# Routed experts computed once over rows sorted by expert, with a block's weights copied by VectorE

**Trace summary.** One profiled execution on the slowest core, in us unless ns is written; L12 is line 12 of the kernel. 1 busy time (PEld: TensorE's weight loads), 2 busy tenths in 40 slices (PEclk: granted clock), 3 DMA queues, 4 the chain that ended last, 5 costly groups with the idle time before them and its releaser, 6 DMA issues. The chain is left out here.

```text
span 3282.6 us, 47070 instructions
## 1 busy us (share of the span) xinstructions
PE 3133.6 (95%) x17568; PEld 1709.1 (52%) x17568; DVE 2269.5 (69%) x4227; ACT 1817.0 (55%) x2635; POOL 648.7 (20%) x1206
## 2 busy tenths in 40 slices
PE   6999989999999999999999999999999999999999
PEld 4545433278645453337864544334786454433487
DVE  6855688666685578856678457885667845798455
ACT  3565656753456665674355566566434656656632
POOL 0221010024122201012412120101341311110033
PEclk9999999999999999999999999999999999999999
DMA  3322022023131202111312120220232212021023
GB/s 138 50 34 46 1 33 37 11 66 113 32 58 30 41 1 39 30 35 61 111 35 45 24 40 1 41 38 26 75 97 43 40 23 38 12 38 30 11 86 98
DMA packets 124680, 148.57 MB, mean 45 GB/s; under 512 B 31576, under 2 KB 82112, under 8 KB 124172
## 3 DMA queue, kind: packets, MB, share of 16 engines
q1 hardware_dynamic: 124452, 145.56, 20.4%
HBM read 75.04 MB, written 4.46 MB: 24 GB/s over the span
## 5 line engine op out<-in xcount | busy, mean ns | idle before, releaser
L807 DVE TENSOR_REDUCE small<-psum 128x1 f32<-128x512 f32 (+6 forms) x1856 | 1127.8, 656 | 208.6 <-PE psum L657 188.5
L767 ACT ACTIVATE work<-psum 128x1024 f32<-128x1024 f32 (+5 forms) x1024 | 917.0, 935 | 409.5 <-PE psum L687 308.4
L657 PE MATMUL psum<-work 96*128 96x512 bf16 (+4 forms) x2688 | 645.2, 309 | 32.2 <-DVE small L807 17.2
L1984 PE MATMUL psum<-rounded_work 128*128 128x512 f32 x2592 | 594.8, 391 | 3.4 <-issue 3.4
L687 PE MATMUL psum<-work 99*128 99x512 bf16 (+4 forms) x2048 | 562.6, 358 | 16.2 <-ACT work L767 12.4
L1984 PEld LDWEIGHTS psum<-rounded_work 128*128 128x128 f32 x2592 | 486.0, 188 | 106.0 <-issue 5.2
L721 PE MATMUL psum<-work 128*32 128x512 f32 (+4 forms) x4480 | 508.4, 525 | 1.6 <-ACT work L767 1.4
L657 PEld LDWEIGHTS psum<-work 96*128 96x128 bf16 x2688 | 236.2, 97 | 522.7 <-DVE small L807 327.9
L687 PEld LDWEIGHTS psum<-work 99*128 99x128 bf16 (+1 forms) x2048 | 177.5, 97 | 199.0 <-ACT work L767 67.8
L2085 ACT CAST rounded_work<-work 128x512 fp32r<-128x512 f32 x144 | 89.4, 621 | 341.5 <-DVE work L2126 319.7
L823 DVE RECIPROCAL small<-psum 128x16 f32<-128x16 f32 x96 | 24.8, 258 | 271.5 <-PE psum L730 271.5
(11 more groups left out here) (292 smaller groups left out, 3777.2 us busy)
## 6 DMA issues: line engine op xcount, KB each, us to landing
work<-work SPq DMA_DIRECT2D x640, 96.0 KB, 3.0
work<-combine SPq DMA_DIRECT2D x64, 512.0 KB, 4.0
work<-in_w_gate SPq DMA_DIRECT2D x64, 128.0 KB, 3.5
work<-in_w_up SPq DMA_DIRECT2D x64, 128.0 KB, 3.4
work<-in_w_down SPq DMA_DIRECT2D x64, 128.0 KB, 3.7
work<-in_x SPq DMA_DIRECT2D x8, 512.0 KB, 4.5
out<-x SPq DMA_DIRECT2D x8, 512.0 KB, 2.9
work<-work SPq DMA_DIRECT2D x128, 14.4 KB, 1.9
```

What stands on the lines that cost most here:

```text
L657: ins = nc.tensor.matmul(dst[:, c * n:(c + 1) * n], A.q_pair[0:ROWS, slot, h, P * i:P * (i + 1)], A.k_of(pair, h)[0:ROWS, s0:s0 + n], star ...
L767: nc.scalar.activation(probs[0:size, n % A.places, :, 0:P * many], banks(2 * (n % 2), 2)[0:size, :, 0:P * many], ACT.Exp, scale=DH ** -0.5 ...
L807: nc.vector.tensor_reduce(tops[:, pair % 2, places[0]:places[-1] + 1:step], src, AX.X, ALU.max) \
L1984: ins = nc.tensor.matmul(dst, a_parts[i], b_parts[j], start=start and n == 0, stop=stop and n == 2, skip_group_check=True)
```

**Timings so far.**

| what | value |
|---|---|
| time, median of 3 | 3284.05 us (3282.78 to 3287.02) |
| profiled execution, span | 3282.6 us |
| PE busy | 3133.6 us (95%) |
| DVE busy | 2269.5 us (69%) |
| ACT busy | 1817.0 us (55%) |
| GpSimd busy | 648.7 us (20%) |
| products of the expert stage (L1984 on PE) | 2592, 594.8 us busy |

**Task.**

```python
logits = flat @ router_w.T
topk_scores, topk_idx = jax.lax.top_k(logits + router_bias, 2)
topk_scores = jax.nn.softmax(topk_scores, axis=-1)
combine = zeros((N, 16)).at[arange(N)[:, None], topk_idx].add(topk_scores)
up_all = einsum('nd,kde->nke', flat, up_proj)        # 16 experts, 256 -> 128
gate_all = einsum('nd,kde->nke', flat, gate_proj)
hidden = silu(gate_all) * up_all
down_all = einsum('nke,ked->nkd', hidden, down_proj) # 128 -> 256
out = einsum('nk,nkd->nd', combine, down_all)
out = out + (silu(flat @ sh_gate.T) * (flat @ sh_up.T)) @ sh_down.T
```

**Patch.** The routed experts leave the passes; a pass keeps the 4 shared units. In its place each pass marks which two experts a row has, ranks the rows of an expert with small bf16 products on PE, and DVE and GpSimd work out a slot for each choice of each row, in blocks of 256 slots that belong to one expert each. The normed rows are stored in DRAM; at the start of the next pass (behind the last pass for the last one) they are read back, get the expert's number and the number of their place in the result, and GpSimd scatters them with indirect DMAs, 16 per pass, into a sorted list in DRAM that a 12 MB DMA had filled with blanks at the start. Behind the last pass all 16 experts' weights lie in SBUF and 47 blocks follow: 256 rows are read, turned, put through one expert in plain fp32, and scattered to their places; DVE reads the block's expert into a register and copies that expert's weights to one of three buffers for PE. Last, the two results of a row are read, weighted and added to x.

```diff
+BLOCK = 256
+BLOCKS = NE + (2 * B * T) // BLOCK - 1
+WIDTH = D + 2
+ROW_BUFFERS, GATHERED, HELD = 3, 4, 3
...
+            nc.sync.dma_start(io["sorted"].rearrange("(n p two) c -> n p (two c)", p=P, two=2), io["blank"][0:1].broadcast_to([BLOCKS, P, 2 * WIDTH])) \
+                .then_inc(*up("blanked", by=16))
...
-            for u in range(2 * LAST + 2):
+            for u in range(UNITS):
                 e, half = expert_unit(u)
...
-                if e >= SHARED:
-                    dve.wait_ge(*at(ROW_LOADED[e % 2], e))
-                    nc.vector.tensor_tensor(value, value, row[e % 2][:, HALF * half:HALF * (half + 1)], ALU.mult).then_inc(*up("unit_full", u))
...
+            if more():
+                unit(1)
...
+                for i in range(NT):
+                    norm_stats(i, x_next[:, i, :])
+                norm_variance("next", 0, NT)
+                best_two()
+                unit(2)
+                norm_root("next", 0, NT)
+                dve.wait_ge(*at("rows_stored"))
+                for i in range(NT):
+                    norm_rows("next", i, x_next)
+                unit(3)
...
+        def rows_sync(tag, b, buffers):
+            sp.wait_ge(*(at_before("rows_stored") if tag == "before" else at("rows_stored")))
+            for n in range(2 * NT):
+                k = n % ROW_BUFFERS
+                if n >= ROW_BUFFERS:
+                    sp.wait_ge(*at(ROW_SENT[k], tag, n - ROW_BUFFERS))
+                nc.sync.dma_start(buffers[k][:, 0:D], io["rows"][b, P * (n // 2):P * (n // 2 + 1), :]).then_inc(*up(ROW_READ[k], tag, n, by=16))
...
+        def rows_gpsimd(tag, b, buffers):
...
+            for n in range(2 * NT):
+                i, j, k = n // 2, n % 2, n % ROW_BUFFERS
+                marks = buffers[k].bitcast(U32)
+                if n >= ROW_BUFFERS:
+                    pool.wait_ge(*at(ROW_SENT[k], tag, n - ROW_BUFFERS))
+                nc.gpsimd.tensor_copy(marks[:, D:D + 1], choice_index[:, NT * j + i:NT * j + i + 1])
+                pool_own(nc.gpsimd.tensor_scalar(marks[:, D + 1:D + 2], twice, float(2 * (T * b + P * i) + j), None, ALU.add))
+                pool.wait_ge(*at(ROW_READ[k], tag, n))
+                nc.gpsimd.indirect_dma_start(out=io["sorted"], out_offset=bass.IndirectOffsetOnAxis(ap=slots[:, NT * j + i:NT * j + i + 1], axis=0),
+                                             in_=buffers[k], in_offset=None, bounds_check=BLOCKS * BLOCK - 1, oob_is_err=False) \
+                    .then_inc(*up(ROW_SENT[k], tag, n, by=16))
...
+        def last_tensor():
+            pe.wait_ge(*at("experts_landed"))
+            for s in range(BLOCKS + 2):
+                if s < BLOCKS:
+                    pe.wait_ge(*at(PAIR_LANDED[s % GATHERED], s))
...
+                    for k in range(KD):
+                        for j in range(2):
+                            ins = nc.tensor.transpose(bank(s % 2)[:, BLOCK * k + P * j:BLOCK * k + P * (j + 1)],
+                                                      gathered[s % GATHERED][:, WIDTH * j + P * k:WIDTH * j + P * (k + 1)], ident[:, :])
+                    ins.then_inc(*up("unit_tensor", "block_spun", s))
+                n = s - 1
+                if 0 <= n < BLOCKS:
+                    pe.wait_ge(*at("unit_scalar", "block_turned", n))
+                    weights = block_weights(n)
+                    pe.wait_ge(*at("unit_vector", "block_fetched", n))
+                    for part in range(2):
+                        for k in range(KD):
+                            ins = nc.tensor.matmul(bank(2 + n % 2)[:, BLOCK * part:BLOCK * (part + 1)],
+                                                   weights[:, D * part + P * k:D * part + P * (k + 1)], block_x[n % 2][:, k, :],
+                                                   start=(k == 0), stop=(k == KD - 1), skip_group_check=True)
+                    ins.then_inc(*up("unit_tensor", "block_projected", n))
+                n = s - 2
+                if 0 <= n < BLOCKS:
+                    pe.wait_ge(*at("unit_vector", "block_multiplied", n))
...
+                    for j in range(2):
+                        ins = nc.tensor.matmul(bank(6 + n % 2)[:, D * j:D * (j + 1)], block_hidden[n % 2][:, P * j:P * (j + 1)],
+                                               weights[:, 2 * D:3 * D], start=True, stop=True, skip_group_check=True)
+                    ins.then_inc(*up("unit_tensor", "block_down", n))
...
+        def last_vector():
+            dve.wait_ge(*at("experts_landed"))
+            for s in range(BLOCKS + 2):
+                if s < BLOCKS:
+                    k = s % HELD
+                    pairs = gathered[s % GATHERED].bitcast(U32).rearrange("p (two c) -> p two c", two=2)
+                    dve.wait_ge(*at(PAIR_LANDED[s % GATHERED], s))
+                    if s >= HELD:
+                        dve.wait_ge(*at(OUT_SENT[k], s - HELD))
+                    nc.vector.tensor_copy(destinations[k], pairs[:, :, D + 1]).then_inc(*up("unit_vector", "destined", s))
+                    number = nc.vector.value_load(gathered[s % GATHERED].bitcast(U32)[0:1, D:D + 1], min_val=0, max_val=NE - 1)
+                    if s >= HELD:
+                        dve.wait_ge(*at("unit_tensor", "block_down", s - HELD))
+                    nc.vector.tensor_copy(fetched[s % HELD], experts[:, bass.ds(number * (3 * D), 3 * D)]).then_inc(*up("unit_vector", "block_fetched", s))
+                n = s - 1
+                if 0 <= n < BLOCKS:
...
+                    nc.vector.tensor_tensor(block_hidden[n % 2], block_silu[n % 2], bank(2 + n % 2)[:, BLOCK:2 * BLOCK], ALU.mult).then_inc(*up("unit_vector", "block_multiplied", n))
+                n = s - 2
+                if 0 <= n < BLOCKS:
+                    dve.wait_ge(*at("unit_tensor", "block_down", n))
+                    if n >= HELD:
+                        dve.wait_ge(*at(OUT_SENT[n % HELD], n - HELD))
+                    nc.vector.tensor_copy(block_out[n % HELD], bank(6 + n % 2)).then_inc(*up("unit_vector", "block_out", n))
...
+        def last_gpsimd():
+            for n in range(BLOCKS):
+                pool.wait_ge(*at("unit_vector", "destined", n))
+                pool.wait_ge(*at("unit_vector", "block_out", n))
+                for j in range(2):
+                    ins = nc.gpsimd.indirect_dma_start(out=io["chosen"], out_offset=bass.IndirectOffsetOnAxis(ap=destinations[n % HELD][:, j:j + 1], axis=0),
+                                                       in_=block_out[n % HELD][:, D * j:D * (j + 1)], in_offset=None, bounds_check=2 * B * T - 1, oob_is_err=False)
+                    ins.then_inc(*up(OUT_SENT[n % HELD], n, by=16))
...
+            picks = io["chosen"].rearrange("(i p two) d -> p i (two d)", p=P, two=2)
+            for c in range(8):
+                nc.sync.dma_start(chunks[c].rearrange("p (i c) -> p i c", i=CHUNK), picks[:, CHUNK * c:CHUNK * (c + 1), :]).then_inc(*up(CHUNK_LANDED[c], c, by=16))
```

More of the change, by code:

```diff
@@ L251, in build_program @@
         for name, ap in io.items():
-            if name.startswith("r_") and name != "r_tri":
+            if name.startswith("r_") and name not in ("r_tri", "r_earlier", "r_twice"):
                 resident[name[2:]] = sb(name[2:], *ap.shape[1:])
@@ L309, in build_program @@
         tri = setup.take(2 * P)
+        earlier = setup.take(P)
         both = ((w1f, w1q), (w2f, w2q))
@@ L766, in heads_scalar @@
                         act.wait_ge(*at("valued", a, *A.order[n - A.places][0:2]))
+                    if a == "own" and n == A.places - 1 and m.trip:
+                        for k in range(ROW_BUFFERS):
+                            act.wait_ge(*at(ROW_SENT[k], "before"))
                     nc.scalar.activation(probs[0:size, n % A.places, :, 0:P * many], banks(2 * (n % 2), 2)[0:size, :, 0:P * many],
@@ L1053, in gated_tensor @@
             for n, (name, k, half) in enumerate(in_units):
+                if n == 0 and m.trip:
+                    pe.wait_ge(*at("unit_scalar", "places_copied", "before"))
                 if n == 3:
@@ L1875, in wide_vector @@
                 norm_rows("wide", k)
-        plain, rounded = Area(work, PADDED), Area(rwork, words)
-        rounded.at = PADDED
-        logits, onehot, comb = (plain.take(NT, NE) for _ in range(3))
+        plain, rounded = Area(work, words), Area(rwork, words)
+        logits, first_choice, second_choice, places, far = (plain.take(NT, NE) for _ in range(5))
+        place_totals = plain.take(NE)
+        member = plain.take(NT * NE, dtype=BF16)
         best = plain.take(NT, 8)
@@ L1884, in build_program @@
         pr = plain.take(4, NT)
-        combT = plain.take(T)
         chosen = plain.take(2, NT)
-        raw = [plain.take(3 * D) for _ in range(2)]
+        slot_sums = plain.take(2 * NT, NE // 2)
+        slot_numbers = plain.take(2 * NT)
+        TABLES_AT = plain.at
+        silu, full = plain.take(2, HALF), plain.take(2, HALF)
+        rounded.at = plain.at = 3328
```

(189 more changed lines are left out.)

230 lines of the change are left out of this document (122 added, 108 removed).

**Forecast.** TensorE was taken as the bound where the change acts, in the expert stage. 3284 - 527 (routed units) + 60 (boundaries) + 45 (last scatters) + 305 (blocks) + 38 (end) = 3205 us, between 3095 and 3310.

**Effect.** The kernel now needs 10.5% more time.

The changed kernel takes 3631.01 us (median of 4 runs, 3629.79 to 3631.62) against 3285.53 us before, a ratio of 1.1049 with a 95% interval of 1.1033 to 1.1064: slower by 345 us, where 3205 us was predicted.

What follows compares the result with a forecast made beforehand.

Steps and rivals of the forecast that it cites:

- The marking DMA of 12 MB: At the start: the 12 MB DMA falls into an idle stretch and costs nothing, estimated from 336 GB/s.
- The strongest way to a slower kernel: Blocks: two scatters take 7 us, register read 1 us more; 10 us a block, 470 in all, 3370 us; slower 0.15.
- What the routed units gave back: Expert stage: 32 routed units of 4.12 us leave each of 4 passes, 527 us saved, all on the path.
- lost at a boundary: Three pass boundaries: lost VectorE cover perhaps 12 us each, slots and 16 GpSimd scatters perhaps 8 more; 60 us in all.
- The last pass's scatters: After the last pass: 16 scatters, three buffers deep, 6.5 us a turn, 35 us; with ranks before them 45 us.
- The 47 blocks of routed rows behind the last pass: VectorE waits for two scatters just fed, so a block takes 6.5 us, not TensorE's 3.5; 305 us.
- The end: Kernel end: 64 multiply-adds of some 0.48 us, with first load and last store, add 38 us.

**Why the prediction was wrong.**

**The main cause.** The kernel got slower because a 12 MB DMA that fills the sorted list with blanks, issued at 29.8 us, ran on one of the 16 DMA engines (share 0.06, 27 GB/s) until about 490 us. The loads of the first attention heads' rows came behind it in the same queue and kept TensorE waiting for 394.6 us; SyncE stood in the issue of the first of them for 287.0 us. With the DMA's outer dimension 48 instead of 47 and all else the same the kernel took 3236.4 us instead of 3631.0; with its partitions (128) in front, 3243.9 us; and that DMA alone, added to the kernel before, took it from 3285.5 to 3678.4 us.

**The step that failed: "The marking DMA of 12 MB falls into an idle stretch and costs nothing".** This DMA, the one that fills the list with blanks, was a term put at nothing, and it cost 387 to 395 us. The stretch was there (in the kernel before, the DMA engines idle from about 36 to 91 us), but the time of the DMA was priced by the 336 GB/s that a mix of other loads had reached, about 37 us, where it took about 460. A rate over all 16 engines is the rate of a DMA that uses 16, and the trace of before had none with 47 in front. The Trainium skill, "DMA: Bandwidth & Descriptors", section "Why a DMA increments its semaphore by 16 and not by 1", says that each access pattern's slowest dimension that is not 1 is looked at, and the largest count up to 16 that divides both is the number of engines used. By that rule 47, a prime, gives one engine and 48 or 128 give sixteen; the runs agree (share 0.06 with 47, 0.78 to 1.07 with 48, 0.95 to 1.03 with 128).

**The strongest way to a slower kernel was sought in the wrong place.** It was put on the scatters of the blocks' results, at 10 us a block and 3370 us in all. They weren't the reason: a block took 6.8 us. That the DMA of the blanks could be slow stood nowhere among the ways to a slower kernel.

**What the routed units gave back** was right in mechanism and sized a little high. Their removal was put at 132 us a pass, with 20 us lost at a boundary, so 112 net. The router's products of the first and the last pass are 2431.5 us apart before and 2114.8 after: 105.6 us net a pass, so 26.2 us are lost at a boundary if the 132 us hold, which no run shows by itself. The loss that was undersized is GpSimd's: its 16 scatters of the rows of the pass before stand ahead of its own work for the heads, and at the three boundaries TensorE waits 17.8, 17.8 and 15.4 us for head transfers that stand behind them, where 8 us had been allowed.

**The last pass's scatters**: 45 us predicted, from a read and a write through three buffers that take 6.5 us a turn. From GpSimd's first slot product (3226.1 us) to the first block's rows (3270.8 us) it is 44.7 us, but that the two meet is luck. Two scatters in a row (start, us, and the idle time before):

```profile
3237.24 1.08 POOL L2258 DMA_INDIRECT sorted<-work,small  x1 [0.78 <-POOL work L2256]
3239.59 1.08 POOL L2258 DMA_INDIRECT sorted<-work,small  x1 [0.78 <-POOL work L2256]
```

They follow each other every 2.35 us, GpSimd takes up the next buffer within 0.02 us of the end of a scatter, and the rest of the turn is its own two small instructions, the 0.78 us behind them and the scatter. So GpSimd's own work set the pace, and not the turn of the buffers, which would have given 2.2 us.

**The 47 blocks of routed rows behind the last pass**: 6.5 us each and 305 us predicted, because VectorE begins an iteration with a wait for the two scatters that it has just fed. In the trace a block is 6.8 us, 2.2 us of work and 4.57 us of that wait, and the blocks take 3594.4 - 3270.8 = 323.6 us. With six buffers for the row numbers in place of three (and the blanks on 16 DMA engines) a block took 3.1 us and the kernel 3071.2 us, against 3243.9 us with three. So the reading of the loop held, and the copy of a block's weights by VectorE (0.56 us) and the register read (under 0.6 us) were not the bound in either kernel.

**The end**, where each row's two results are read, weighted and added: 38 us predicted, 3630.2 - 3594.4 = 35.8 us measured.

With the DMA of the blanks on 16 engines the kernel took 3236 to 3244 us, inside the forecast's range of 3095 to 3310, but 42 to 52 us faster than before where 79 us was forecast. On one engine the forecast had the wrong sign.

**What to carry to other kernels.**

Before a large DMA is called free, read how many DMA engines it will use, from the outer dimension of both its sides, and not only the idle time that it falls into: one more block of padding was worth 395 us here. Moving such a DMA to another queue doesn't cure it: issued by ScalarE the same DMA still left the kernel at 3579 us. In a loop over a few buffers, look at which wait stands first in the engine's order: a small buffer of row numbers, 2 words a partition, tied VectorE to the scatter's round trip and cost 173 us.

**What the runs showed of the hardware that was not expected.**

- One DMA engine moved 27 GB/s of this DRAM-to-DRAM copy, in packets of 44 KB. All 16 moved 12 MB in 41.8 us with 264 KB blocks in front (packets of 44 KB, 317 GB/s) and in 72.8 us with the partitions in front (packets of 2 KB, 206 GB/s), a factor of 1.7 at full width from the shape of the copy.
- Behind the one-engine DMA in the same queue, SyncE's issue of one 96 KB transfer took 287.0 us, where 0.6 us is usual.
- Beside it in another queue, one small packet of the other transfers got through for each 44 KB packet (36 of either in 60 us), and TensorE waited for them up to 94.1 us at a time.
- A scatter of 128 rows of 1 KB kept GpSimd for 0.98 us and had landed 2.4 us after its start (median). Behind a pair of them VectorE stood still for 4.57 us.
- In the blocks TensorE's granted clock was 0.86 of full speed in the window shown while it was busy 61% of it, and 1.00 when it was full.
